# Last stage of a Mamba block with mixture gate and expert layer: tokens moved from the free axis to the partitions

## What was changed

The last stage works on 32 tiles of 128 tokens x 1024 channels, two tiles to a unit, with the tokens on the partitions. The activations (bf16 x, channels on the partitions) are the stationary side and the weights move, 512 columns at a time; each token tile has a PSUM tile of 1024 columns, in a ring of three. Sums over the channels come from the accumulating output of the VectorE and ScalarE instructions that are there anyway; mean and reciprocal root are numbers per partition, and the root is a power on GpSimd. The normed x is turned by 8 TensorE transposes per tile and copied from PSUM by ScalarE. The biases fg_b and be are added by TensorE from three bf16 rows, which GpSimd makes at the end of its part of the first stage. The gate is a tanh. GpSimd takes the difference of x and the stored products. x is read in both layouts, and the output is written with tokens first. Beside the scan, the products of y and w_out are turned likewise: 24 tiles of 128 tokens x 2 halves of 512 columns in place of 6 chunks x 8 tiles, with y loaded 128 tokens at a time and w_out held; they are 48 pieces of 16 matmuls as before.

```diff
+def pe_steps():
+    steps = []
+    for k in range(-1, NUNIT + 1):
+        steps += [("T", k - 1, 0), ("T", k - 1, 1), ("N", k + 1, 0), ("G", k + 1, 0), ("M", k - 1, 0),
+                  ("E", k - 1, 0), ("N", k + 1, 1), ("G", k + 1, 1), ("E", k - 1, 1)]
+    return [(kind, k, j) for kind, k, j in steps
+            if 0 <= k < NUNIT and (kind != "N" or 2 * k + j >= NT)]
...
+        Lt = [sb(f"Lt{i}", [128, D], F32, sc_) for i in range(NL)]
+        psP = [ps(f"psP{i}", [128, D], sc_) for i in range(3)]
+        psT = [ps(f"psT{i}", [128, CS], sc_) for i in range(2)]
...
+            def load_yt(k, h, tile, half):
+                b, s0 = divmod(tile * 128, S)
...
+                yt = y_hbm[b, 8 * half, :, s0:s0 + 128]
+                e.dma_start(out=ap3(wsl[k % NW], 0, [[1024, 128], [128, 8], [1, 128]]),
+                            in_=RawAP(yt.tensor, yt.offset,
+                                      [[S, 128], [128 * S, 8], [1, 128]])
...
+            def add_bias(out, which):
+                for h in range(2):
+                    at = which * D + h * CS
+                    mm = e.matmul(out[:, h * CS:(h + 1) * CS], onesr[:, :],
+                                  brow[:, at:at + CS], start=False, stop=True)
+                return mm
...
+                elif kind == "G":
+                    out = pair("G", t)
+                    e.wait_ge(s_xT, k + 1)
                     for kc in range(NMC):
+                        for h in range(2):
+                            e.matmul(out[:, h * CS:(h + 1) * CS],
+                                     xT[k % 3][:, kc * 256 + j * 128:kc * 256 + j * 128 + 128],
+                                     xb[:, kc * D + h * CS:kc * D + (h + 1) * CS],
+                                     start=(kc == 0), stop=False)
+                    if t == 0:
+                        e.wait_ge(s_browl, 16)
+                    add_bias(out, 0).then_inc(s_pair, 1)
+                elif kind == "T":
+                    wait(e, s_xlnT, t - 1)
+                    if j == 1:
+                        wait(e, s_logit, k)
+                    e.wait_ge(s_xlnb, t + 1)
+                    out = psT[j][:, :].bitcast(BF16)
+                    for kc in range(NMC):
+                        mm = e.transpose(out[:, kc * 128:(kc + 1) * 128],
+                                         xlnb[j][:, kc * 128:(kc + 1) * 128], ident[:, :])
+                    mm.then_inc(s_turn, 1)
                 elif kind == "M":
+                    e.wait_ge(s_xlnT, 2 * k + 2)
+                    for i in range(2):
                         for kc in range(NMC):
+                            mm = e.matmul(psT[1][:, i * 8:(i + 1) * 8],
+                                          xlnT[(2 * k + i) % 4][:, kc * 128:(kc + 1) * 128],
+                                          wgb[:, kc * 8:(kc + 1) * 8],
+                                          start=(kc == 0), stop=(kc == NMC - 1))
+                    mm.then_inc(s_rout, 1)
...
+            def gate(t):
+                r = RING["G", t]
+                e.wait_ge(s_pair, r + 1)
+                wait(e, s_v, t - 3)
+                e.activation(out=th[t % 4][:, :], in_=psP[r % 3][:, :], func=AF.Tanh,
+                             scale=0.5).then_inc(s_gate, 1)
...
+                e.activation(out=junk[n % 2][:, :], in_=Lt[t % NL][:, :], func=AF.Square, scale=1.0 / 32,
+                             accum_out=total[t // 2][:, t % 2:t % 2 + 1]).then_inc(sem, 1)
...
+            def take_turned(t):
+                e.wait_ge(s_turn, t + 1)
+                if t >= 4:
+                    e.wait_ge(s_pair, RING["E", t - 4] + 1)
+                e.activation(out=xlnT[t % 4][:, :], in_=psT[t % 2][:, :].bitcast(BF16),
+                             func=AF.Copy).then_inc(s_xlnT, 1)
...
+                own.mark(e.scalar_tensor_tensor(d[:, :], th[t % 4][:, :], -1.0, d[:, :],
+                                                ALU.add, ALU.mult))
+                own.settle()
+                e.scalar_tensor_tensor(L[:, :], d[:, :], 0.25, L[:, :], ALU.mult, ALU.add,
+                                       accum_out=sum1[k][:, j:j + 1]).then_inc(s_v, 1)
...
+            def variance(k, which, s1, s2, var, eps, written, squared, done):
+                e.wait_ge(written, 2 * k + 2)
+                own.settle()
+                own.mark(e.scalar_tensor_tensor(msq[which][:, :], s1[k][:, :], 1.0 / (D * D),
+                                                s1[k][:, :], ALU.mult, ALU.mult))
+                own.settle()
+                e.wait_ge(squared, 2 * k + 2)
+                e.scalar_tensor_tensor(var[k][:, :], s2[k][:, :], eps, msq[which][:, :],
+                                       ALU.add, ALU.subtract).then_inc(done, 1)
+            def shift(k, s1, rst, nmr, done):
+                e.wait_ge(done, k + 1)
+                own.mark(e.scalar_tensor_tensor(nmr[k][:, :], s1[k][:, :], -1.0 / D,
+                                                rst[k][:, :], ALU.mult, ALU.mult))
+            def first_norm(t):
+                k, j = divmod(t, 2)
+                one = slice(j, j + 1)
+                L = Lt[t % NL]
+                wait(e, s_turn, t - 1)
+                own.settle()
+                e.tensor_scalar(xlnb[j][:, :], L[:, :], rst1[k][:, one], nmr1[k][:, one],
+                                ALU.mult, ALU.add).then_inc(s_xlnb, 1)
+                e.wait_ge(s_xlnb, t + 1)
+                own.mark(e.tensor_scalar(L[:, :], L[:, :], rst1[k][:, one], nmr1[k][:, one],
+                                         ALU.mult, ALU.add))
...
+            def expert(t):
+                k, j = divmod(t, 2)
+                r = RING["E", t]
+                L = Lt[t % NL]
+                e.wait_ge(s_pair, r + 1)
+                own.settle()
+                e.scalar_tensor_tensor(L[:, :], psP[r % 3][:, :], bps[k][:, j:j + 1], L[:, :],
+                                       ALU.mult, ALU.add,
+                                       accum_out=sum2[k][:, j:j + 1]).then_inc(s_w, 1)
+            def second_norm(t):
+                k, j = divmod(t, 2)
+                one = slice(j, j + 1)
+                L = Lt[t % NL]
+                own.settle()
+                e.tensor_scalar(L[:, :], L[:, :], rst2[k][:, one], nmr2[k][:, one],
+                                ALU.mult, ALU.add).then_inc(s_o, 1)
+            for k in range(-1, NUNIT + 2):
+                if 2 <= k:
+                    expert(2 * (k - 2) + 1)
+                if 0 <= k < NUNIT:
+                    mixture(2 * k)
+                    mixture(2 * k + 1)
+                if 1 <= k <= NUNIT:
+                    logits(k - 1)
+                if 0 <= k < NUNIT:
+                    variance(k, 0, sum1, sqr1, var1, EPS / 4, s_v, s_sq1, s_var1)
+                if 2 <= k:
+                    variance(k - 2, 1, sum2, sqr2, var2, EPS, s_w, s_sq2, s_var2)
+                if 1 <= k <= NUNIT:
+                    best(k - 1)
+                if NT // 2 <= k + 1 < NUNIT:
+                    new_feature(2 * (k + 1))
+                if 0 <= k < NUNIT:
+                    shift(k, sum1, rst1, nmr1, s_rst1)
+                    first_norm(2 * k)
+                    first_norm(2 * k + 1)
+                if NT // 2 <= k + 1 < NUNIT:
+                    new_feature(2 * (k + 1) + 1)
+                if 1 <= k <= NUNIT:
+                    expert(2 * (k - 1))
+                if 2 <= k:
+                    shift(k - 2, sum2, rst2, nmr2, s_rst2)
+                    second_norm(2 * (k - 2))
+                    second_norm(2 * (k - 2) + 1)
...
+            def bias_rows():
+                own = Chain(e, s_pool)
+                e.wait_ge(s_xb, 1)
+                bst = xs[0][0:65, 0:2048]
+                part = xs[0][0:65, 2048:3072].bitcast(BF16)
+                rows = xs[0][0:65, 3072:4096].bitcast(BF16)
+                for i in range(3):
+                    e.dma_start(out=xs[0][32 * i:32 * i + 1, 0:D],
+                                in_=fg_b.unsqueeze(0)).then_inc(s_bst, 16)
+                    e.dma_start(out=xs[0][32 * i:32 * i + 1, D:2 * D],
+                                in_=be.unsqueeze(0)).then_inc(s_bst, 16)
+                own.mark(e.memset(rows[:, :], 0.0))
+                e.wait_ge(s_bst, 96)
+                for i in range(3):
+                    own.mark(e.tensor_copy(part[:, :], bst[:, :]))
+                    own.settle()
+                    own.mark(e.tensor_copy(rows[32 * i:32 * i + 1, :], part[32 * i:32 * i + 1, :]))
+                    own.settle()
+                    if i < 2:
+                        own.mark(e.tensor_tensor(bst[:, :], bst[:, :], part[:, :], ALU.subtract))
+                        own.settle()
+                own.settle()
+                e.dma_start(out=brow_hbm, in_=rows[:, :]).then_inc(s_brow, 16)
+            bias_rows()
             after_first(e)
...
+            def difference(t):
+                k, j = divmod(t, 2)
```

(189 more changed lines are left out.)

474 lines of the change are left out of this document (161 added, 313 removed), and 13 rows, old and new, of the table after.

## The program it belongs to

```python
def attn(x, ...):                     # x: 16 x 2048 x 1024
    xi, z = split(x @ in_proj_w)      # 2 x 2048 channels
    xi = silu(causal_conv4(xi) + conv_b)
    dt, Bm, Cm = split(xi @ x_proj_w) # 64, 16, 16
    dt = softplus(dt @ dt_proj_w + dt_proj_b)
    y = selective_scan(xi, dt, -exp(A_log), Bm, Cm, D) * silu(z)
    new_features = y @ out_proj_w
    fg = sigmoid(x @ fg_w + fg_b)
    return fg * x + (1.0 - fg) * new_features

def ffn(x, Wg, bg, We, be):
    logits = x @ Wg + bg                       # 8 logits per token
    best_p = max(softmax(logits))
    return (x @ We + be) * best_p

x = layernorm(x + attn(x))
x = layernorm(x + ffn(x))
```

## Where the time went without the edit

| what | us or share |
|---|---|
| time, median of 3 executions (3350.74 to 3357.33) | 3354.18 |
| span of the profiled execution, slowest core | 3347.0 |
| spans of the 8 cores in it | 3325.1 to 3347.0 |
| last scan instruction starts | 2764.1 |
| first load of the last stage starts | 2773.9 |
| TensorE busy from 2800 to 3347 us | 448.6 |
| VectorE busy from 2800 to 3347 us | 388.6 |
| ScalarE busy from 2800 to 3347 us | 264.9 |
| granted TensorE clock from 2800 to 3100 us | 0.90 to 0.96 |
| granted TensorE clock from 3100 to 3250 us | 1.00 |
| DMA busy share, slices 27 to 32 of 40 (2175 to 2677 us) | 0.7 0.5 0.5 0.4 0.4 0.3 |

### Its profile

One profiled execution on the slowest core, in us unless ns is written; L12 is line 12 of the kernel. 1 busy time (PEld: TensorE's weight loads), 2 busy tenths in 40 slices (PEclk: granted clock), 3 DMA queues, 4 the chain that ended last, 5 costly groups with the idle time before them and its releaser, 6 DMA issues.

```text
span 3347.0 us, 57216 instructions; the slowest of 8 cores (3325.1 to 3347.0 us)
## 1 busy us (share of the span) xinstructions
PE 2611.6 (78%) x16674; PEld 1330.9 (40%) x16992; DVE 2991.5 (89%) x1924; ACT 2347.5 (70%) x3121; POOL 2381.9 (71%) x1133
## 2 busy tenths in 40 slices
PE   5868888877877878778788877768888865887994
PEld 2324444443344444434444444334444432333442
DVE  4879999999999999998999999999999994687666
ACT  4477887877788878778888887777776653555542
POOL 1248999989899999888999998889999990000000
PEclk9959999998699999977999999689999977998997
DMA  9732122132212112313121222175544307023202
GB/s 257 240 90 61 53 65 67 56 95 58 79 58 58 59 51 64 102 40 95 55 65 55 64 79 73 46 201 155 162 146 150 116 23 242 14 86 116 76 26 76
DMA packets 219950, 307.37 MB, mean 92 GB/s; under 512 B 38753, under 2 KB 126849, under 8 KB 218561
## 3 DMA queue, kind: packets, MB, share of 16 engines
q1 hardware_dynamic: 215234, 288.74, 28.7%
q0 software_dynamic: 4416, 14.93, 1.5%
HBM read 209.20 MB, written 94.40 MB: 91 GB/s over the span
## 4 chain that ended last, share of the span: by engine, by line
DVE 28%; issue 27%; PE 26%; ACT 10%; DMA 5%; POOL 1%; DVEq 1%; SPq 1%; ACTq 0%; POOLq 0%; another core or an unknown queue 0%
DVE hb L1605 20%; PE psb L1030 5%; ACT da L1366 3%; PE psY L1046 3%; PE psG L945 3%; PE psG L991 2%; PE psR L1123 2%; DVE Lb L1667 2%; PE psS L1096 2%; PE psR L1113 2%; PE psR L1153 1%; PE psY L1054 1%; DVE cacc L1520 1%; DMA wstage<-w_in 1%; DMA uc<-u_hbm 1%
## 5 line engine op out<-in xcount | busy, mean ns | idle before, releaser
L1770 POOL TENSOR_TENSOR prod<-hb,warena 128x1024 bf16<-128x1024 bf16 x960 | 2066.0, 2184 | 193.7 <-DVE hb L1605 174.4
L1366 ACT ACTIVATE da<-dt,acol 128x1024 f32<-128x1024 f32 x1024 | 1168.1, 1148 | 494.5 <-DVE hb L1605 487.9
L1605 DVE TENSOR_TENSOR_SCAN hb<-da,hstate,psb 128x1024 bf16<-128x1024 f32 x512 | 1155.9, 2326 | 21.1 <-PE psb L1030 20.1
L1605 DVE TENSOR_TENSOR_SCAN hb<-da,psb 128x1024 bf16<-128x1024 f32 x512 | 1128.1, 2265 | 48.0 <-PE psb L1030 40.4
L1030 PE MATMUL psb<-warena,dut 128*128 128x128 bf16 x8192 | 681.0, 231 | 260.9 <-DVE hb L1605 249.9
L1030 PEld LDWEIGHTS psb<-warena,dut 128*128 128x128 bf16 x8192 | 544.1, 103 | 644.2 <-issue 584.8
L1046 PE MATMUL psY<-prod,ident 128*128 128x512 bf16 x1860 | 616.4, 407 | 43.8 <-DVE ybf L1577 24.6
L945 PE MATMUL psG<-xb,wsl 128*128 128x512 bf16 x1504 | 412.3, 394 | 57.3 <-ACT dt L1254 31.2
L945 PEld LDWEIGHTS psG<-xb,wsl 128*128 128x128 bf16 x1536 | 150.3, 100 | 263.2 <-issue 109.6
L962 PE MATMUL psG<-xip,csl 128*128 128x512 bf16 x747 | 203.3, 390 | 29.8 <-ACT dt L1254 14.2
L1752 POOL TENSOR_TENSOR dt<-dt,spx 128x1024 f32<-128x1024 f32 x64 | 150.8, 2356 | 67.6 <-ACT spx L1214 67.6
(11 more groups left out here) (130 smaller groups left out, 2737.5 us busy)
## 6 DMA issues: line engine op xcount, KB each, us to landing
wsl<-w_hbm SPq DMA_DIRECT2D x96, 256.0 KB, 2.9
wsl<-wc_hbm SPq DMA_DIRECT2D x96, 256.0 KB, 3.6
wstage<-w_in SPq DMA_DIRECT2D x16, 1024.0 KB, 11.9
usb<-u_hbm SPq DMA_DIRECT2D x64, 256.0 KB, 3.0
zsb<-z_hbm SPq DMA_DIRECT2D x64, 256.0 KB, 4.4
y_hbm<-ybf SPq DMA_DIRECT2D x64, 256.0 KB, 3.7
Lb<-x_fm SPq DMA_DIRECT2D x8, 2048.0 KB, 12.9
out_fm<-Lb SPq DMA_DIRECT2D x8, 2048.0 KB, 6.9
```

The lines of the kernel that those rows point to most:

```text
L1366: e.activation(out=da[i % NDA][:, :], in_=dt32[g % 2][:, :], func=AF.Exp, scale=acol[:, dc * 16 + n:dc * 16 + n + 1]).then_inc(s_da, 1)
L1605: e.tensor_tensor_scan(hb[Q % 2][:, (n % GN) * SH:(n % GN + 1) * SH], da[i % NDA][:, :], psb[i % 2][:, :], hstate[:, col:col + 1] if sh el ...
L1770: e.tensor_tensor(prod[i % NPR][:, :], hb[(i // GN) % 2][:, n % GN * SH:(n % GN + 1) * SH], warena[:, 16384 + n * SH:16384 + (n + 1) * SH] ...
```

## On the chip

New time over old: 0.9507, so faster.

| | before | after |
|---|---|---|
| time, median | 3355.76 us (4 executions) | 3210.24 us (4 executions, 3186.0 to 3241.19) |
| ratio | | 0.9507, 95% interval 0.9465 to 0.9549 |
| median over the 8 cores in the profiled execution: GpSimd's first instruction on dt, which opens the scan | 198.0 us | 223.2 us |
| first load of the last stage | from 2758.7 to 2773.9 us | from 2782.3 to 2803.4 us |
| scan, from that instruction to the first load of the last stage | 2568.5 us | 2574.8 us |

In two of the four executions after, the cores of one die (four of the eight) had a lower clock (0.86 to 0.88); the ratio leaves them out, and 0.9507 of 3355.76 is 3190 us. The kernel is 4.9% faster: about 165 us by the ratio, 156 us between the medians of the two profiles. The change saves 188 us in the last stage, and the scan starts 25 later.

The account below looks back on a forecast made before the run. The prediction took TensorE to bound the last stage, with VectorE close behind. The stage falls by 133 us to about 440, and bias rows (3) and small packets (2) add 5: 3354 - 133 + 5 = 3226 us, range 3165 to 3290.

Parts of the forecast that it names:

- TensorE bounds the last stage: Last stage, 573 us before the change: TensorE sets its time, busy 449 of the last 547 us against VectorE's 389.
- TensorE's work, forecast to fall from 449 to 325 us: Last stage: products with ones remove 168 us and spreading products about 10; bias products add 28, transposes 26.
- I keep the idle time of before, about 100 us: Last stage: about 100 us of idle time stays on top of TensorE's 325 us of work.
- 5 for a colder clock: Last stage: a small allowance for a lower clock, which with work and idle time makes 430 us.
- six passes at 1.23 us: VectorE, last stage: about six passes over 1024 columns per tile, 235 us, within some 300 us close behind TensorE.
- The first load, 10 us for 17.4: Start of the last stage: the first load, cut into smaller pieces, takes 10 us where it took 17.4.
- The bias rows, 3 us: First stage: GpSimd makes the bias rows from 131 us, just in time before 195, costing 3 us.
- The small packets beside the scan, 2 us: Scan: y tiles arrive in packets of 256 bytes, where DMA is at half its capacity, costing 2 us.
- the way to a slower kernel: Packets cost 10 us in each of 12 scan groups, GpSimd's differences slow VectorE, stage saves only 80: 3400 us; slower 0.05.

## Review

### Why the prediction was right

The time was forecast at 3226 us, in a range of 3165 to 3290; 3210 was measured, 3190 by the ratio. The direction and the range held. The account behind them did so only in part. The last stage came out 58 us shorter than forecast and the scan started 22 us later than forecast; that these two errors went against each other is luck.

In what follows a unit is two tiles of 128 tokens. The new last stage has 16 units, and in the last four TensorE also multiplies y by w_out. "The sums" are the products with matrices of ones that the old layout needed for the norms.

**The main cause.** The last stage fell from 570.1 to 381.7 us. The change takes work off both engines that paced it, TensorE and VectorE; 93 of the 188 us are shown to come from that. In the kernel before, with seven of eight of the sums left out and nothing else touched, the stage was still 543.5 us, 27 less. With VectorE's 64 mean subtractions (78 us busy) left out as well it was 477.5, 93 less than before. VectorE's share alone was not run. In the kernel after, with products as costly as the sums put back on constants, where nothing waits for them, it was 496.6: 115 more than without them, and still 73 less than before. So the sums are worth 27 us where VectorE's round is just behind, and 115 where that round has been shortened. A colder clock has a part in the 27: without the sums the granted clock fell from 0.94 to 0.88. Cores of one execution that were granted 0.1 less took about 20 us longer for the stage, so by estimate some 12 us of gain or a little more were lost to it.

**"TensorE bounds the last stage": the step that failed.** The forecast read this from busy time, 449 us for TensorE against VectorE's 389 in the last 547. Busy time in those records does not say which engine sets the round. In the old stage the chain of waits went from one to the other: between 2850 and 3000 us the largest groups of TensorE's products made 38% of it, those of VectorE 23%. Without the sums these were 11% and 42%. In the new stage TensorE's records show 142.5 of 148.5 us busy over eight units, and yet it is VectorE that goes from instruction to instruction with no wait over 0.6 us. Taking all the bias products, 28 us by the forecast, off TensorE gave 8 us; taking GpSimd's difference of x and the stored products out of VectorE's way gave 18.

**TensorE's work, forecast to fall from 449 to 325 us.** Its busy time in the new stage is 342 us. TensorE's own round is 16.85 us in each of the first 12 units, measured with GpSimd's difference out of the way, and 31.3 in the last four: 327 us, close to the 325. The terms behind it were less close. The sums were priced at 168 us by their busy time; put back, they showed 186 us busy and cost 137, so the busy times of neighbouring products are not all time that they take. The bias products showed 38 us busy for 28 forecast, the transposes 18 for 26.

**"I keep the idle time of before, about 100 us", with 5 for a colder clock.** This is where the stage came out 58 us shorter than the 440 forecast. Above TensorE's 327 us there are 54: about 21 are the 12 units at VectorE's pace (18.56 us on average, less 16.85), 12 pass from the first load to the first product, the rest is filling and draining the pipeline. The clock was not colder either: 0.93 to 1.00 was granted from 2850 to 3150 us. The old idle time belonged to the old order of work: TensorE waited 35.8 us for the squares, 33.6 for the cast of x (25.5 of it once) and 22.7 for the normed x, and ScalarE loaded an activation table 42 times at 1.28 us. Now no product waits for a square, and ScalarE loads one table in the stage, since the gate is a tanh and the roots are GpSimd's. How the 96 us that lie between the old stage without sums and mean passes and the new one are shared between these was not measured singly, so for them the cause stays open.

**VectorE, "six passes at 1.23 us" and some 300 us in all.** It was busy 265 us. Three of the six passes are TENSOR_SCALAR and take 0.81 us alone. The Trainium skill says in "VectorE: DVE Perf Modes", section "The perf-mode tier table", that an f32 tensor_scalar from SBUF runs at twice the rate of an f32 tensor_tensor. Here it is 0.81 against 1.22 us for 1024 columns, which agrees in direction, at 1.5 times the rate.

**The first load, 10 us for 17.4.** It took 9.8.

**The bias rows, 3 us.** This term was mis-sized: the scan starts 25 us later, and 19 of these are the bias rows'. The forecast priced only whether GpSimd would be ready in time, and it was, at 181 us. It left out what GpSimd does to VectorE meanwhile. With the arithmetic on the rows left out and all their loads kept, the stretch from GpSimd's store of the cast weights to the start of the scan fell from 95.6 to 78.4 us, where the kernel before has 76.4. The other 6 us lie ahead of that store, where kernels with the same first stage differ by 7.

**The small packets beside the scan, 2 us, and the way to a slower kernel.** The scan took 2574.8 us where it took 2568.5; the loads of 256 KB of y land in 4.3 us, where those of w_out took 3.6. Of the 10 us that each of the 12 groups of scan might have lost, nothing came. The other half of that way, that GpSimd's f32 differences slow VectorE in the last stage, did come: it cost the 18 us that went with the difference.

### What to carry to other kernels

Before a stage is called bound by an engine, ask how long the next engine's round is: here 389 us of VectorE stood behind 449 of TensorE, and taking 7/8 of the sums off TensorE alone gave 27 us. A layout that lightens both is what paid. Statistics that live on the partitions turn sums over channels into accumulator outputs and two-pass norms into one pass, and they need no product with ones. Work moved to GpSimd to use its idle time is not free: it must be laid where VectorE does nothing that is slowed beside it, here not beside the convolution of the first stage and not beside the norm's passes.

### What the runs showed of the hardware

GpSimd slows VectorE by whole instructions. A TENSOR_SCALAR of 1024 f32 columns took 0.81 us alone and 2.42 to 2.69 beside a GpSimd TENSOR_TENSOR of 2.1 to 2.6 us; a bf16 SCALAR_TENSOR_TENSOR of 512 columns took 0.75 us alone and up to 4.49 beside one of 4.04 to 4.32; even a copy of 3 columns took 4.02 where it takes 0.17. The length follows GpSimd's instruction and not VectorE's. The Trainium skill says in "SBUF — State Buffer", section "Who interferes with whom", that VectorE's two-port modes and its instructions with two SBUF inputs contend with a GpSimd instruction that reads SBUF for one pair of ports, and that whoever comes second waits for the other's whole instruction. The lengths here agree with that: the norm instructions of 2.42 and 2.69 us and the convolution instruction of 4.49 us each ended 0.55 us after the GpSimd instruction that they lay on.

TensorE's busy time hid slack: over eight units it was busy for 96% of the time in the records, but 9% of the round could be taken away (18.56 to 16.85 us) without any change to its work.
